# Ternary weights' scales taken out of a feed-forward stage, with two fetchers at its opening and a reordered end of the third sum

## The chip, the cores and the metric

One NeuronCore of a Trainium2 chip runs the whole program. The metric is the time of one execution on the device in microseconds (us), the median of the runs. TensorE multiplies, VectorE and ScalarE do the elementwise work, GpSimd (POOL) issues the indirect transfers, SyncE (SP) the direct ones.

## The reference, cut to what matters

The input is 6250 nodes of 512 features and 100000 edges sorted by target. Four blocks follow one another, each adding to `x` what it computes from the layer-normalised `x`:

```python
x = x + relu(gcn(relu(norm(gcn(ln(x), W1))), W2)) * size_factors   # edges: gather and segment sum
wq = clip(round(wg / scale), -1, 1) * scale   # groups of 128 inputs, scale = mean|wg| + eps
x = x + bitlinear(silu(bitlinear(ln(x), w_gate)) * bitlinear(ln(x), w_up), w_down)   # 512 -> 1408 -> 512
x = x + ln(x) + alpha * (mean_of_neighbours(ln(x)) @ W.T + b)
x = x + switch_of_16_experts(ln(x))          # argmax route, capacity 468
```

A quantized weight is -1, 0 or 1 times the scale of its output row and its group of 128 inputs. There are four such groups in the 512 inputs of gate and up.

## The kernel before, in words

The rows stand in 49 tiles of 128. The stages follow one another behind a barrier: A (degrees, first hidden), B (first sum, all weights quantized), C (second sum and the feed-forward block), D (the third sum with its routing, then the experts).

**Stage B.** `quantize` makes the ternary weights on VectorE, times the scale. TensorE turns them, ScalarE copies them rounded (`wgu[0]`, the high part), VectorE writes the rest (`wgu[1]`, the low part). 320 of the 784 columns of edge messages are not fetched by GpSimd but picked on the chip: `low` (ScalarE) builds a one-hot of the source's lane, `products` multiplies it with `parts`, `select` (VectorE) keeps the right tile. GpSimd fetches the other 464 at the same time (`gather_units`, line 120).

**Stage C.** GpSimd fetches all 784 columns (`msg_c`). The 49 tiles are taken as seven times a group of four and a group of three (`GROUPS`). For each group the 1408 hidden rows come in 11 steps. A step is `gate`, `up` and `down`. In `hidden` (line 1319) gate and up are each 12 products into one bank, `pG` or `pU`: four input groups times high weight by high row, high by low, low by high. ScalarE's `silu` reads `pG` (line 1395), VectorE multiplies with `pU` (line 1488), ScalarE rounds the product into `hT` (line 1402), VectorE writes its low part (line 1491), and `down` of the step before runs behind `up` (line 1344, three products a tile). So TensorE waits for `silu` and for the product of line 1488 of the step before.

The function `groups` holds an order written out by hand, the same for every engine. At the places (step, 0), (step, 1), (step, 2), which come behind gate, up and down, it puts the work for the group ahead (`build`, a one-hot of 20 columns and its split messages, lines 162 to 169 and 1438; `sums`, lines 215 to 225; `layer1`; `stats`; `scale`; `norm`; `turn`) and for the group behind (`residual`, line 1497; its statistics, line 1452; `scale_rows`, a square root on ScalarE that takes a table load; `rows`, lines 1416, 1419 and 1510). Each engine works its queue in this order, and waits where a value is missing:

```python
ahead = {(0, 1): [(part.sums, 0)]} | {(j, 2): [(part.build, j)] for j in range(1, 4)} | {
    (1 + j, 1): [(part.sums, j)] for j in range(1, 4)} | {
    (5, 2): [(part.layer1, 0)], ...
behind = {(1 + j, 0): [(part.rows, j)] for j in range(4)} | {
    (0, 0): [(part.residual, None)],
    (0, 2): [(part.scale_rows, None)]}
```

The eight PSUM banks of stage C are `acc4` (4), `pG`, `pU`, `pB` and a copy of the lane numbers (`tiota`) that the one-hot of line 169 reads.

**Stage D.** GpSimd fetches rows of 1024 half-precision numbers (line 1725), VectorE builds one-hots, TensorE sums (line 1874). The function `third` and its `plan` put the routing of the seven tiles before into this loop: `stats`, `norm`, `turn`, `logits`, `routes`, `cumulate`, `place`, `fill`, `filled`, and `finish`, which scales the rows (line 2066) and stores them. Behind the loop the last two sevens are written out by hand, with the turning of the first expert's weights between them. GpSimd may fetch the experts' rows (line 1735) when the table of indices stands; then 64 expert products follow (line 1969).

Of the kernel before, what the change touches and what calls it, by code (L numbers as in the profile page):

```python
# [4 lines left out]
F32 = mybir.dt.float32  # L5
# [11 lines left out]
P = 128  # L17
# [5 lines left out]
G = 7  # L23
# [23 lines left out]
assert 4 * M * P <= E and 4 * M % V == 0 and M % MB == 0 and 4 * MB == U  # L47
CN = CQ + NT + 1
# [183 lines left out]
def groups(loop, part):  # L232
# [4 lines left out]
    def run(steps, body, g):  # L237
# [10 lines left out]
    ahead = {(0, 1): [(part.sums, 0)]} | {(j, 2): [(part.build, j)] for j in range(1, 4)} | {  # L248
        (1 + j, 1): [(part.sums, j)] for j in range(1, 4)} | {
        (5, 2): [(part.layer1, 0)],  # L250
        (6, 0): [(part.layer1, 1)],
        (6, 1): [(part.layer1, 2)],
        (6, 2): [(part.layer1, 3)],
        (7, 0): [(part.stats, None)],
        (8, 0): [(part.scale, None)],
        (8, 2): [(part.norm, 0), (part.norm, 1)],
        (9, 0): [(part.turn, 0), (part.norm, 2)],
        (9, 1): [(part.turn, 1), (part.norm, 3)],
        (9, 2): [(part.turn, 2)],
        (10, 0): [(part.turn, 3)]}  # L260
# [46 lines left out]
class Part:  # L307


    def __init__(self, gate=nothing, up=nothing, down=nothing, build=nothing, sums=nothing, layer1=nothing,  # L310
                 stats=nothing, scale=nothing, norm=nothing, turn=nothing, residual=nothing, scale_rows=nothing, rows=nothing,
# [4 lines left out]
        self.residual, self.scale_rows, self.rows = residual, scale_rows, rows  # L316
# [3 lines left out]
def program(nc, x, src, dst, node_vec, W1, b1, gamma, beta, W2, b2, w_gate, w_up, w_down,  # L320
            alpha, Wg, bg, switch_w, switch_b, expert_w, expert_b, out):
    with ExitStack() as whole:
# [50 lines left out]
        firsts = sb(convs, "firsts", [P, NT], F32)  # L373
        degroot = sb(convs, "degroot", [P, NT], F32)
# [364 lines left out]
        wgu = [sb(ffn, f"wgu_{n}", [P, 2 * FB, DK, P], F32R) for n in ("hi", "lo")]  # L739
# [10 lines left out]
        with ExitStack() as ctx:  # L750
# [111 lines left out]
            def _(dve):  # L862
                own = Steps(dve, s["dve"])

                def quantize(w, q, n, done):
# [10 lines left out]
                    nc.vector.tensor_tensor(q[0], q[0], bc(scale.unsqueeze(2), full), ALU.mult).then_inc(done, 1)  # L876

                def wide(q):
                    j = q % 2
                    dve.wait_ge(w_in[j], (q // 2 + 1) * 16)  # L880
                    quantize(wraw[:, j], [wq[:, j], under_q[:, 0:DK]], DK, s["wq"])
                    dve.wait_ge(s["wq"], q + 1)

                def wide_rest(q):
                    j, at = q % 2, q // 2 + q % 2 * FB
                    dve.wait_ge(s["hi"], q + 1)
                    nc.vector.tensor_tensor(wgu[1][:, at].rearrange("p a c -> p (a c)"), pW[:, j].rearrange("p a c -> p (a c)"),
# [285 lines left out]
        with ExitStack() as ctx:  # L1173
# [59 lines left out]
            def _(sp):  # L1233
# [15 lines left out]
                for k in range(G):  # L1249
                    load_x(0, k)  # L1250
# [1155 lines left out]
```

## Time and profile before

| what | value |
|---|---|
| median of three runs | 3629.93 us (3611.75 to 3630.06) |
| the profiled execution | 3631.9 us, span 3630.2 us |
| TensorE busy | 2807.3 us (77%), granted clock 0.888 |
| VectorE, ScalarE, GpSimd busy | 1954.0, 1052.7, 2091.4 us |
| gate and up, line 1319, 3696 products | 1182.4 us busy |
| down, line 1344, 1617 products | 417.7 us busy |

The span runs from the first to the last instruction. Busy time of matmuls counts from a modelled start to a modelled end and overlaps the next one's load, so the spacing of starts tells their cost better. Stage C runs from 816.8 to 2277 us, its feed-forward steps from 943.25 to 2263. The clock is the share of full speed that was granted.

### The profile page before, as it was taken

How to read it: one execution, taken by the hardware profiler on the slowest of the kernel's cores; microseconds unless marked ns; L12 is line 12 of the kernel's file. 1: busy time of each engine (PE TensorE's matmuls, PEld its weight loads, DVE VectorE, ACT ScalarE, POOL GpSimd, SP SyncE). 2: the span in 40 equal slices, each digit the busy share in tenths (PEclk: the TensorE clock that was granted, in tenths of full speed). 3: DMA queues.
4: the chain of work that ended last, by engine and by line, in shares of the span. 5: the costliest groups of instructions: out<-in, count | busy, mean ns of one | idle time of the engine just before them, and what ended most of it. 6: DMA issues, size and time to landing. Idle time of an engine off the chain costs nothing. (4 is left out here: it accounts for less than half of the span.)

```text
span 3630.2 us, 57642 instructions
## 1 busy us (share of the span) xinstructions
PE 2807.3 (77%) x16329; PEld 2043.3 (56%) x16330; DVE 1954.0 (54%) x3572; ACT 1052.7 (29%) x1689; POOL 2091.4 (58%) x2187
## 2 busy tenths in 40 slices
PE   6956555210799999999989999577887878788799
PEld 6945544210578777777777878233433434334687
DVE  8788898951354454545454543433344343443576
ACT  3445555000133232323233322201121212223444
POOL 0067777757777777777700000677777777772354
PEclk9677778555799999999999999799999999998799
DMA  3122242002133332333332323677777777784564
GB/s 102 53 64 52 48 102 40 5 6 38 27 94 97 87 99 78 103 79 103 89 102 79 99 84 96 209 221 233 226 236 238 238 237 241 232 243 157 173 209 130
DMA packets 237097, 458.26 MB, mean 126 GB/s; under 512 B 80956, under 2 KB 102700, under 8 KB 236866
## 3 DMA queue, kind: packets, MB, share of 16 engines
q0 software_dynamic: 112384, 235.97, 25.2%
q1 hardware_dynamic: 124482, 219.41, 18.6%
q8 instruction: 121, 1.98, 0.2%
q14 instruction: 110, 0.90, 0.1%
HBM read 388.49 MB, written 73.25 MB: 127 GB/s over the span
## 5 line engine op out<-in xcount | busy, mean ns | idle before, releaser
L120 POOL DMA_INDIRECT msg_c<-hid_rows,srcT x784 | 757.9, 967 | 249.8 <-issue 234.1
L1725 POOL DMA_INDIRECT rows<-xn_rows,srcT x784 | 743.1, 948 | 272.1 <-issue 247.1
L1874 PE MATMUL pV<-rows,oh 128*128 x2240 | 549.1, 392 | 125.6 <-issue 55.6
L120 POOL DMA_INDIRECT msg_b<-hid_rows,srcT x464 | 456.5, 984 | 148.0 <-issue 137.1
L1874 PEld LDWEIGHTS pV<-rows,oh 128*128 x2240 | 222.1, 100 | 437.6 <-issue 263.3
L1344 PE MATMUL acc<-wd,hT 128*128 128x512 f32 x1617 | 417.7, 407 | 2.9 <-issue 1.1
L1319 PE MATMUL pG<-xT,wgu_hi 128*128 128x512 f32 (+1 forms) x1232 | 366.1, 379 | 9.7 <-issue 8.0
L1319 PE MATMUL pU<-xT,wgu_hi 128*128 128x512 f32 (+1 forms) x1232 | 361.4, 375 | 15.2 <-DVE sil L1488 14.9
L1344 PEld LDWEIGHTS acc<-wd,hT 128*128 128x128 f32 x1617 | 308.9, 194 | 78.5 <-issue 14.0
L2182 DVE SCALAR_TENSOR_TENSOR oh<-ids,bases,dstT 128x896 f32 x160 | 184.2, 1151 | 226.7 <-issue 163.5
L2170 DVE TENSOR_TENSOR agg<-agg,pV x161 | 110.2, 685 | 322.6 <-PE pV L1874 322.4
L1708 POOL IOTA bases<- 128x49 f32 x1 | 0.2, 183 | 454.7 <-POOLq L339 454.7
L1319 PEld LDWEIGHTS pG<-xT,wgu_hi 128*128 128x128 f32 x1232 | 228.8, 190 | 52.2 <-issue 20.7
L1319 PEld LDWEIGHTS pU<-xT,wgu_hi 128*128 128x128 f32 x1232 | 227.6, 190 | 52.9 <-issue 25.5
L1109 PE MATMUL pG<-parts,los 128*128 128x200 bf16 x1920 | 219.5, 284 | 37.3 <-ACT los L1077 19.4
L1109 PEld LDWEIGHTS pG<-parts,los 128*128 128x128 bf16 x1920 | 199.3, 113 | 55.8 <-ACT los L1077 27.7
L1319 PE MATMUL pG<-xT,wgu_lo 128*128 128x512 f32 (+1 forms) x616 | 228.0, 370 | 0.0
L1319 PE MATMUL pU<-xT,wgu_lo 128*128 128x512 f32 (+1 forms) x616 | 226.9, 368 | 0.0
L1488 DVE TENSOR_TENSOR sil<-pU,sil 128x512 f32<-128x512 f32 (+1 forms) x154 | 95.8, 622 | 239.1 <-PE pU L1319 229.9
L1902 PE MATMUL pW<-wgT,aT 128*128 128x512 f32 x392 | 187.9, 624 | 34.2 <-DVEq L2205 34.1
L1402 ACT CAST hT<-sil 128x512 fp32r<-128x512 f32 (+1 forms) x154 | 87.2, 567 | 410.3 <-DVE sil L1488 410.3
L1395 ACT ACTIVATE sil<-pG 128x512 f32<-128x512 f32 (+1 forms) x154 | 83.9, 545 | 421.6 <-PE pG L1319 417.7
(383 smaller groups left out, 4434.2 us busy)
## 6 DMA issues: line engine op xcount, KB each, us to landing
wd<-wd_rows SPq DMA_DIRECT2D x154, 512.0 KB, 3.4
we<-in_L_ffn_expert_w SPq DMA_DIRECT2D x16, 1024.0 KB, 8.7
msg_c<-hid_rows,srcT POOLq DMA_INDIRECT x784
x_rows<-xr SPq DMA_DIRECT2D x49, 256.0 KB, 4.2
xn_rows<-pair SPq DMA_DIRECT2D x49, 256.0 KB, 2.1
rows<-xn_rows,srcT POOLq DMA_INDIRECT x784
res<-x_rows SPq DMA_DIRECT2D x49, 256.0 KB
x_rows<-agg SPq DMA_DIRECT2D x49, 256.0 KB, 4.3
```

What stands on the lines that cost most here:

```text
L120: nc.gpsimd.indirect_dma_start(msg[:, c, :], None, table, bass.IndirectOffsetOnAxis(ap=srcT[:, c:c + 1], axis=0)).then_inc(landed[u % 2], 16)
L1109: last = nc.tensor.matmul(into, los[:, g % 2, b, k * P:(k + 1) * P], parts[:, j, b].rearrange("p f h -> p (f h)"), start=(b == 0 and j == ...
L1319: last = nc.tensor.matmul(ps[:, 0:n], w[:, c, :], v[:, c, :], start=(m == 0), stop=(m == len(terms) - 1))
L1344: last = nc.tensor.matmul(acc4[j][:], h, wd[:, slot, w, :], start=(f == 0 and m == 0), stop=(f == FB - 1 and m == 2))
L1395: nc.scalar.activation(sil[:, 0:n], pG[:, 0:n], ACT.Silu).then_inc(s["silu"], 1)
L1402: nc.scalar.copy(hT[:, slot, 0, 0:n], sil[:, 0:n]).then_inc(s["h_hi"], 1)
L1488: nc.vector.tensor_tensor(sil[:, 0:n], pU[:, 0:n], sil[:, 0:n], ALU.mult).then_inc(s["hmul"], 1)
L1725: nc.gpsimd.indirect_dma_start(rows[:, u % RING, c, :], None, xn2_rows, bass.IndirectOffsetOnAxis(ap=srcT[:, u * Q + c:u * Q + c + 1], axi ...
L1874: last = nc.tensor.matmul(pV[:, ds(to, 1), :].rearrange("p a d -> p (a d)"), oh[:, ds(to, 1), c, :].rearrange("p a d -> p (a d)"), rows[:, ...
L1902: nc.tensor.matmul(pW[:], aT[:, k % 2, c, :], wgT[:, c, :], start=(c == 0), stop=False)
L2170: nc.vector.tensor_tensor(at, at, pV[:, ds((v + 1) % 2, 1), :].rearrange("p a b -> p (a b)"), ALU.add).then_inc(s["added"], 1)
L2182: nc.vector.scalar_tensor_tensor(oh[:, ds(v % 2, 1)].rearrange("p a q n -> p (a q) n"), bc(ids.unsqueeze(1), (P, Q, P)), bases[:, ds(tile, ...
```

## The change

In stage C the scale is no longer in the weights. Stage B leaves the even input groups as -1, 0, 1 (exact, so without a low part) and the odd ones times the ratio of the odd group's scale to the even one's. A bank sums one pair of groups with five products, and the pair's scale is applied when the bank is read: ScalarE reads one bank of gate into `gate_sum` (SBUF), VectorE adds the other, `silu` reads the sum; the same for up, with ScalarE on the second bank and VectorE on the first. `pU[1]` is the bank `pG[0]`, so TensorE waits for ScalarE's reading of each before it writes the other. `tiota` moves to SBUF to free its bank. The order by hand is changed. At the opening of stage C the first 32 of 784 columns are picked on the chip as in stage B. In stage D `place` is split in three in the loop, and at the end the weights' turning moves behind the routing, `finish` of the sixth seven moves between the turns, and the last stores wait for the first expert's rows. The core of the diff, with what recurs left out:

```diff
+MC = 8
-    ahead = {(0, 1): [(part.sums, 0)]} | {(j, 2): [(part.build, j)] for j in range(1, 4)} | {
-        (1 + j, 1): [(part.sums, j)] for j in range(1, 4)} | {
-        (5, 2): [(part.layer1, 0)], (6, 0): [(part.layer1, 1)], (6, 1): [(part.layer1, 2)], (6, 2): [(part.layer1, 3)],
-        (7, 0): [(part.stats, None)],
-        (8, 0): [(part.scale, None)],
-        (8, 2): [(part.norm, 0), (part.norm, 1)],
-        (9, 0): [(part.turn, 0), (part.norm, 2)],
-        (9, 1): [(part.turn, 1), (part.norm, 3)],
-        (9, 2): [(part.turn, 2)],
+    ahead = {(0, 1): [(part.sums, 0)], (1, 2): [(part.build, 1)], (4, 2): [(part.sums, 3)]} | {
+        (j, 2): [(part.sums, j - 1), (part.build, j)] for j in (2, 3)} | {
+        (5, 0): [(part.layer1, 0)], (5, 1): [(part.layer1, 1)], (5, 2): [(part.layer1, 2)], (6, 0): [(part.layer1, 3)],
+        (6, 1): [(part.stats, None)],
+        (7, 0): [(part.scale, None)],
+        (7, 2): [(part.norm, 0), (part.norm, 1)],
+        (8, 0): [(part.turn, 0), (part.norm, 2)],
+        (8, 2): [(part.turn, 1), (part.norm, 3)],
+        (9, 1): [(part.turn, 2)],
         (10, 0): [(part.turn, 3)]}
-    behind = {(1 + j, 0): [(part.rows, j)] for j in range(4)} | {
+    behind = {(2 + j, 0): [(part.rows, j)] for j in range(4)} | {
         (0, 0): [(part.residual, None)],
-        (0, 2): [(part.scale_rows, None)]}
+        (0, 2): [(part.stats_rows, None)],
+        (1, 1): [(part.scale_rows, None)]}
...
 # stage B, VectorE, 22 times
-                    nc.vector.tensor_tensor(q[0], q[0], bc(scale.unsqueeze(2), full), ALU.mult).then_inc(done, 1)
+                    own.step(nc.vector.tensor_copy(wscale[:, at, :], even))
+                    own.step(nc.vector.reciprocal(sc[:, 1, 0:DK // 2], even))
+                    own.step(nc.vector.tensor_mul(sc[:, 2, 0:DK // 2], odd, sc[:, 1, 0:DK // 2]))
+                    nc.vector.tensor_tensor(odd_blocks, odd_blocks, bc(sc[:, 2, 0:DK // 2].unsqueeze(2), (P, DK // 2, P)),
+                                            ALU.mult).then_inc(s["wq"], 1)
...
 # stage C
-            pG = pb(ctx, "pG", [P, 4 * P], F32)
-            pU = pb(ctx, "pU", [P, 4 * P], F32)
+            pG = [pb(ctx, f"pGc{e}", [P, 4 * P], F32) for e in range(2)]
+            pU = [pb(ctx, "pU0", [P, 4 * P], F32), pG[0]]
-            tiota = pb(ctx, "tiles_c", [P, 512], F32)[:, 0:P]
+            tiota = sb(ctx, "tiles_c", [P, P], F32)[:]
-                gather_units(nc, pool, hid2_rows, srcT, msg, landed, s["msg"])
+                gather_units(nc, pool, hid2_rows, srcT, msg, landed, s["msg"], 4 * MC // V)
...
 # TensorE
-                    terms = [(w, v, c) for c in range(DK) for w, v in ((hi, x_hi), (hi, x_lo), (lo, x_hi))]
+                    terms = ((hi[:, a, :], x_hi[:, a, :]), (hi[:, a, :], x_lo[:, a, :]), (hi[:, b, :], x_hi[:, b, :]),
+                             (hi[:, b, :], x_lo[:, b, :]), (lo[:, e, :], x_hi[:, b, :]))
...
-                    wait_alone(pe, s["silu"], steps_before(i, g, f) + 1, s["fence_pe"])
-                    hidden(pG, i, g, f, 0).then_inc(s["gate_ps"], 1)
+                    wait_alone(pe, s["up_b"], step + 1, s["fence_pe"])
+                    hidden(pG[0], g, f, 0, 0).then_inc(s["gate_ps"], 1)
+                    wait_alone(pe, s["gate_b"], step + 1, s["fence_pe"])
+                    hidden(pG[1], g, f, 0, 1).then_inc(s["gate_ps"], 1)
...
-                    wait_alone(pe, s["hmul"], steps_before(i, g, f) + 1, s["fence_pe"])
-                    hidden(pU, i, g, f, 1).then_inc(s["up_ps"], 1)
+                    wait_alone(pe, s["up_a"], step + 1, s["fence_pe"])
+                    hidden(pU[0], g, f, 1, 0).then_inc(s["up_ps"], 1)
+                    wait_alone(pe, s["gate_a"], step + 1, s["fence_pe"])
+                    hidden(pU[1], g, f, 1, 1).then_inc(s["up_ps"], 1)
 # ScalarE, gate and up
+                    act.wait_ge(s["silu"], step + 1)
+                    act.wait_ge(s["gate_ps"], 2 * step + 1)
+                    nc.scalar.activation(gate_sum[:, 0:n], pG[0][:, 0:n], ACT.Identity, scale=wscale[:, f, 0:1]).then_inc(s["gate_a"], 1)
                     act.wait_ge(s["h_lo"], step + 1)
-                    act.wait_ge(s["gate_ps"], step + 1)
-                    nc.scalar.activation(sil[:, 0:n], pG[:, 0:n], ACT.Silu).then_inc(s["silu"], 1)
+                    act.wait_ge(s["gate_b"], step + 2)
+                    nc.scalar.activation(sil[:, 0:n], gate_sum[:, 0:n], ACT.Silu).then_inc(s["silu"], 1)
...
+                    act.wait_ge(s["hmul"], step + 1)
+                    act.wait_ge(s["up_ps"], 2 * step + 2)
+                    nc.scalar.activation(up_sum[:, 0:n], pU[1][:, 0:n], ACT.Identity, scale=wscale[:, FB + f, 1:2]).then_inc(s["up_b"], 1)
                     act.wait_ge(s["hmul"], step + 2)
 # VectorE, gate and up
+                    dve.wait_ge(s["gate_ps"], 2 * step + 2)
+                    dve.wait_ge(s["gate_a"], step + 1)
+                    nc.vector.scalar_tensor_tensor(gate_sum[:, 0:n], pG[1][:, 0:n], wscale[:, f, 1:2], gate_sum[:, 0:n],
+                                                   ALU.mult, ALU.add).then_inc(s["gate_b"], 1)
...
+                    dve.wait_ge(s["up_b"], step + 2)
+                    nc.vector.scalar_tensor_tensor(up_sum[:, 0:n], pU[0][:, 0:n], wscale[:, FB + f, 0:1], up_sum[:, 0:n],
+                                                   ALU.mult, ALU.add).then_inc(s["up_a"], 1)
+                    dve.wait_ge(s["up_a"], step + 2)
                     dve.wait_ge(s["silu"], step + 2)
-                    dve.wait_ge(s["up_ps"], step + 1)
-                    nc.vector.tensor_tensor(sil[:, 0:n], pU[:, 0:n], sil[:, 0:n], ALU.mult).then_inc(s["hmul"], 1)
+                    nc.vector.tensor_tensor(sil[:, 0:n], up_sum[:, 0:n], sil[:, 0:n], ALU.mult).then_inc(s["hmul"], 1)
...
 # stage D, the loop's plan
-                    (1, 0): (("place", 0),),
-                    (1, 1): (("finish", 0), ("fill", 0)), (2, 0): (("finish", 1), ("filled", 0)),
+                    (1, 0): (("token", 0),),
+                    (1, 1): (("place", 0),),
+                    (2, 0): (("map", 0),),
+                    (2, 1): (("finish", 0), ("fill", 0)), (3, 0): (("finish", 1), ("filled", 0)),
...
 # stage D's end: TensorE, then SyncE
-                turn_weights(0, 0)
-                turn_weights(0, 1)
                 turn(G - 1, 0)
...
                 cumulate(G - 1, None)
+                turn_weights(0, 0)
+                turn_weights(0, 1)
                 fill(G - 1, None)
...
+                for k in range(G):
+                    finish(G - 2, k)
                 place(G - 1, None)
-                for i in range(G - 2, G):
-                    for k in range(G):
-                        finish(i, k)
+                sp.wait_ge(er_in[0][ET - 1], 16)
+                for k in range(G):
+                    finish(G - 1, k)
```

## Rows read from the trace of the kernel before

**Rows 1.** Windows (us; length; busy by engine, TensorE's clock, DMA): opening, two groups.

```profile
811.00:943.25 132.25, 17.02 (x136) 7.58 (x137) 32.40 (x66) 9.29 (x17) 95.83 (x101) 0.50 0.16 29
1325.41:1428.92 103.51, 100.43 (x498) 79.01 (x499) 42.31 (x83) 29.05 (x46) 77.27 (x81) 0.98 0.31 81
1428.92:1517.30 88.38, 81.38 (x500) 71.54 (x498) 48.31 (x98) 30.06 (x52) 67.36 (x70) 0.96 0.39 104
```

**Rows 2.** Timeline of TensorE (start us, us): products of a step, four tiles, then three.

```profile
1366.33 0.63 PE L1319 MATMUL pU<-xT,wgu_hi 128*128 128x512 f32 x2
...
1369.13 2.91 PE L1344 MATMUL acc<-wd,hT 128*128 128x512 f32 x12
...
1495.49 0.51 PE L1319 MATMUL pU<-xT,wgu_hi 128*128 128x384 f32 x2
...
1497.57 2.24 PE L1344 MATMUL acc<-wd,hT 128*128 128x512 f32 x9
```

**Rows 3.** Timeline of ScalarE in a group of three tiles, from a table load on.

```profile
1438.95 1.28 ACT L1407 ACT_TABLE_LOAD   x1
...
1441.77 0.49 ACT L1395 ACTIVATE sil<-pG 128x384 f32<-128x384 f32 x1
1442.15 0.80 ACT L1416 ACTIVATE xn<-xr,small 128x512 f32<-128x512 f32 x1
1442.99 0.62 ACT L1419 CAST pair<-xn 128x512 f16<-128x512 f32 x1
```

**Rows 4.** Timeline of VectorE in the same group: the low part, twice running.

```profile
1445.45 0.59 DVE L1491 TENSOR_TENSOR hT<-sil,hT 128x384 fp32r<-128x384 f32 x1 [0.65 <-ACT hT L1402]
...
1453.93 0.56 DVE L1491 TENSOR_TENSOR hT<-sil,hT 128x384 fp32r<-128x384 f32 x1 [0.65 <-ACT hT L1402]
```

**Rows 5.** Timeline of VectorE where that group opens: residual, statistics, first product.

```profile
1431.71 2.48 DVE L1497 TENSOR_TENSOR xr<-xr,acc 128x512 f32<-128x512 f32 x4
...
1437.67 0.56 DVE L1488 TENSOR_TENSOR sil<-pU,sil 128x384 f32<-128x384 f32 x1 [0.23 <-DVE small L1458]
```

**Rows 6.** Lines by form of the feed-forward stage: one of VectorE's, one of ScalarE's (mean ns after busy).

```profile
L1446 DVE SCALAR_TENSOR_TENSOR xr<-xn,small,xr 128x512 f32<-128x512 f32 x45 | 33.9, 754 | 73.7 <-ACT xn L1371 73.5
L1371 ACT ACTIVATE xn<-pB,dinv 128x512 f32<-128x512 f32 x45 | 30.9, 687 | 44.5 <-PE pB L1303 44.5
```

**Rows 7.** The gather's line by tile (min/median/max ns), and the fourth tile's first operation.

```profile
L120 POOL DMA_INDIRECT msg_c<-hid_rows,srcT x784: 939/944/1465, 817.5 to 1823.7; - x196
...
908.93 0.24 DVE L162 CAST mstage<-msg_c 128x160 bf16 x1 [15.22 <-POOLq L116]
```

**Rows 8.** Timeline of stage B: the parts' copies, and two selections one after the other.

```profile
189.62 5.98 DVE L936 COPY parts<-own 128x400 bf16<-128x400 bf16 x3 [1.82 <-PEq L339]
...
563.22 1.42 DVE L906 SCALAR_TENSOR_TENSOR masked<-iota,hiT,pG 128x200 f32<-128x200 f32 x4
...
566.02 1.42 DVE L906 SCALAR_TENSOR_TENSOR masked<-iota,hiT,pG 128x200 f32<-128x200 f32 x4 [0.20 <-PE pG L1109]
```

**Rows 9.** Timeline, VectorE and GpSimd side by side, at two places of the opening.

```profile
910.10 2.82 DVE L169 TENSOR_TENSOR onehot<-tiles_c,dstT 128x2560 bf16<-128x2560 f32 x1
...
911.31 0.94 POOL L120 DMA_INDIRECT msg_c<-hid_rows,srcT  x1 [0.30 <-issue]
...
917.24 0.75 DVE L1446 SCALAR_TENSOR_TENSOR xr<-xn,small,xr 128x512 f32<-128x512 f32 x1 [3.77 <-ACT xn L1371]
917.55 1.26 POOL L120 DMA_INDIRECT msg_c<-hid_rows,srcT  x1 [0.30 <-issue]
```

**Rows 10.** Timeline at the third sum's end: the last stores, the first expert's rows.

```profile
3372.35 8.55 SPq L1790 DMA_DIRECT2D out<-agg  x14
...
3380.66 0.94 POOL L1735 DMA_INDIRECT er<-x_rows,index  x1 [84.70 <-DMA out<-agg]
...
3388.80 0.81 ACT L2082 ACTIVATE xe<-er 128x512 f32<-128x512 f32 x1 [12.14 <-DMA er<-x_rows,index]
```

**Rows 11.** Waits between 2290 and 3300 us: GpSimd for its ring.

```profile
POOL rows L1725 <- DVEq L2188: 10.4, 10, 2.8
```

More of the change, by code:

```diff
@@ L310, in __init__ @@
     def __init__(self, gate=nothing, up=nothing, down=nothing, build=nothing, sums=nothing, layer1=nothing,
-                 stats=nothing, scale=nothing, norm=nothing, turn=nothing, residual=nothing, scale_rows=nothing, rows=nothing,
+                 stats=nothing, scale=nothing, norm=nothing, turn=nothing, residual=nothing, stats_rows=nothing, scale_rows=nothing,
+                 rows=nothing,
                  enter=nothing, leave=nothing):
@@ L1250, in _ @@
                     load_x(0, k)
+                for g in range(LR, MC):
+                    low(g)
                 def gate(i, g, f):
@@ L1277, in _, with products @@
             def _(pe):
-                for n in ("used", "silu", "hmul", "xT_lo"):
+                for n in ("used", "silu", "hmul", "xT_lo", "gate_b", "up_a", "up_b"):
                     pe.sem_inc(s[n], 1)
                 pe.sem_inc(s["down"], 2)
+                def products(g):
+                    pe.wait_ge(s["ohs"], g + 1)
+                    if g >= 2:
+                        pe.wait_ge(s["masked"], g - 1)
+                    for k in range(4):
+                        into = acc4[g % 2 * 2 + k // 2][:, k % 2 * H * HT:(k % 2 + 1) * H * HT]
+                        for b in range(2):
+                            for j in range(3):
+                                last = nc.tensor.matmul(into, los[:, g % 2, b, k * P:(k + 1) * P], parts[:, j, b].rearrange("p f h -> p (f h)"),
+                                                        start=(b == 0 and j == 0), stop=(b == 1 and j == 2))
+                    last.then_inc(s["prod"], 1)
+                pe.wait_ge(s["parts"], 1)
+                for g in range(MC):
+                    products(g)
                 pe.wait_ge(s["small_in"], SMALL_IN)
@@ L1792, in _ @@
                 sp.wait_ge(s["bg3"], 1)
-                third(sp.Fori, ((1, load), (0, None), (-2, keep), (0, None)), *plan(place=place, finish=finish),
+                third(sp.Fori, ((1, load), (0, None), (-2, keep), (0, None)), *plan(token=place, finish=finish),
                       lambda i: None, lambda: None)
@@ L2332, in _ @@
                 dve.sem_inc(s["indexed"], 1)
+                for c in range(DK):
+                    weights_rest(0, c)
                 rows_rest(*experts[0])
```

171 lines of the change are left out of this document (123 added, 48 removed).

## The prediction

> **What bounds the kernel now.** I read the windows first. In stage C, once the products run, TensorE is busy 100.4 of 103.5 us in a group of four tiles and 81.4 of 88.4 in a group of three, at a clock of 0.98 and 0.96; VectorE is busy half as long [rows 1]. So TensorE sets the pace there, most surely in the group of four. The opening is another case: 132.3 us in which TensorE is busy 17 and GpSimd 96 [rows 1]. Then I read the timelines of one step, since a change that takes work from TensorE and gives it to two engines with strict queues is decided by waits, and not by shares.
>
> **TensorE's saving.** Twelve products of 512 columns take 1366.33 to 1369.13, 0.233 us each; of 384 columns 1495.49 to 1497.57, 0.173 each [rows 2]. Four of 24 go per step: 0.93 us and 0.69. Over 77 steps of each kind that is 72 + 53 = 125 us, the most that this part can give. A step of three tiles falls from 6.2 to 5.5 us.
>
> **What each step gains on the other engines.** ScalarE gets two readings of a bank, VectorE two readings with a sum. The nearest rows are a scaled ScalarE reading of 512 columns from PSUM, 0.687, and VectorE's scale-and-add, 0.754 [rows 6]; for 384 columns I take 0.56 and 0.61, bounds 0.49 (the silu) [rows 3] and 0.69 for the first, 0.55 and 0.75 for the second. In busy time all this fits. But it joins two chains that ran side by side. Before, `silu` waited only for TensorE and for the low part of the step before, so it and the two ScalarE operations of `rows` could run while VectorE built a one-hot. Now `silu(f)` waits for VectorE's second reading of gate, which stands in VectorE's queue behind that one-hot, and ScalarE's reading of up stands behind `silu` and `rows`. TensorE needs that reading before it may write `pG[0]` for the next step.
>
> **One step with a one-hot and a row, three tiles.** Before, low part to low part is 1445.45 to 1453.93, 8.48 us [rows 4]. After it the following lie in a line, with about 0.05 a hop: VectorE's gate reading 0.66; silu, row and its half-precision copy, 0.38 + 0.84 + 0.52 by their starts [rows 3]; ScalarE's up reading 0.61; VectorE's 0.71. The row's low part on VectorE (0.61) now lies beside ScalarE's reading. 8.48 - 0.61 + 3.7 = 11.6 us. TensorE's own work there is 5.5 and 0.7 for the sums, so it waits. For four tiles the same sum gives 12.3 us against 8.1 of work. There are three such steps in a group of three tiles and two in a group of four.
>
> **The start of a group of three,** counted from its first product. The one-hot of the step before ends at 3.1; gate's reading 3.7; the residual, 2.48 [rows 5], 6.2; up's reading 6.8; product and low part 8.6; the statistics, 3.45 between residual and product [rows 5], now stand behind this step: 12.05. Gate, silu and both readings of up: 14.4. Product, rounding, then table load and root (1.28 [rows 3] and 0.2): 17.0; the scales 1.65: 18.7; the one-hot, some 6.15 from the end of the low part: 24.9; gate's reading 25.5; the load of the silu's table, 1.28, which I place behind that wait: 26.8; silu, row, readings, product: the third low part starts at 31.1. Before it started at 1453.93 - 1428.92 = 25.0 [rows 1, 4]. So +6.1. Two more periods at 11.6 instead of 8.48 add 6.2. The rest of the group took 88.4 - 42.0 = 46.4 before. After, TensorE has 40.4 us of work from there on (six steps of 5.54, four convolutions and four turns, the last down), and walking the queues leaves 9.5 of waits: the second convolution behind the row's two operations 1.7, the root and its table load 2.2, the first turn behind `norm` 1.7, later turns and gate readings 2.7, the last down 1.2. It begins 2.0 before the low part: 47.9, +1.5. **A group of three grows by 14 us.** The reordering (sums a place later, rows a step later) gives the one-hot its time, and in exchange puts statistics and scales in line before it.
>
> **A group of four** has more slack: the same walk gives 105.5 for 103.5, **+2**. The first group, without rows and residual, gains 6. The last has no one-hots and its gain of 7.6 goes into its start: 0. Stage C's products: 6 x 14 + 6 x 2 - 6 + 0 = **+90 us**. Where a queue's slack was misjudged by a third of these waits, each group moves by 4 and 3: bounds +50 and +130.
>
> **The opening.** GpSimd starts at 817.5, and the fourth tile, which needs 72 columns, is built at 908.93; a column takes (1823.7 - 817.5) / 784 = 1.28 us over the whole gather, nearly 1.25 undisturbed [rows 7]. With 32 columns picked on the chip 40 remain, 40 us less. The picking must be done by then: parts 5.98 us, then a selection each 2.8 us [rows 8], the first at half clock, so eight are done near 851, and three tiles at 5 us each bring us to 866, before the 869 at which the columns have come. It is not the later one, but only by 3 us; the small transfers of the stage go out behind the first four lane loads, some 2 us later, and are wanted much later. VectorE's three one-hots now read two operands in SBUF. A one-hot with one operand in PSUM left GpSimd's call beside it at 0.94, while an operation with both in SBUF had one at 1.26 [rows 9]. In proportion that is 1.2 us a one-hot; nothing and all of 2.82 are the bounds, and as GpSimd is at work three quarters of the time I take 2.1. **-34 us**, bounds -40 and -28. In the Trainium skill ("SBUF — State Buffer", "SBUF: two separate sides") the port pair that these two engines share is locked for a whole instruction; by that the term would be -31.5, and the trace agrees in direction with 1.26 against 0.94.
>
> **Stage B** gets three small operations 22 times and two half-size ones in place of whole: near zero, behind GpSimd's fetching, which ends the stage; uncovered it costs some 6 us.
>
> **The third sum.** In the loop `place` no longer stops VectorE for one long stretch; GpSimd's waits for its ring there are 10.4 us [rows 11], which bounds the gain; I take 5. At the end the root comes ahead of the weights' copies (about 5 us) and two turnings leave the turns' line (2 us). The first gather is issued at 3380.66 and its rows arrive by 3388.80, with 14 stores of 8.55 us sent just before [rows 10]; seven of them now wait for it: 4 us. But `finish` shares ScalarE with the turns, and the weights' second half now ends close to the rows' arrival. **-11** for the end, bounds -18 and +3. Together -16.
>
> **Sum.** +90 - 34 - 16 = +40. The execution shown took 3631.9 (span 3630.2) and stands 2.0 over the median, so 3672 for it and 3670 for the median. A change under 0.5% (18 us) can't be told from none here.
>
> **Rivals.**
> 1. *The chain hides under the columns' spare time: faster.* If the steps with a one-hot keep their 8.48 us, because the silu and row overlap more than I walked, 17 of 22 steps bring their saving: 14 us a pair of groups, 98 in all. Chain ends cost 14 x 1.3 = 18, and the six starts their 6: -44. With opening and end: 3536; without the late starts 3500. For: TensorE idles only 3 to 7 us a group now. Against: the order of the queues, and that 8.48 is already over TensorE's 6.9. It decides from a period of some 9 us. Chance 0.33.
> 2. *The pauses bring the clock down: slower still.* Pauses of 2 to 8 us recur four times in a group; the group of three, with the longer waits, already stands at 0.96 against 0.98 [rows 1], and the opening, mostly idle, at 0.50. If each long pause leaves 2 us of products at half speed, 1 us is lost each: some 24, so 3694. Chance 0.12.
> 3. *The split buys nothing:* readings and saving cancel in stage C, within some 20 of today, and only the ends count: 3620 to 3640. Chance 0.12.
> The forecast's mechanism has 0.43.
>
> **Numbers.** Forecast 3670; its own range from the bounds is 3630 to 3715. Both signs are likely, so the range for 8 in 10 reaches to rival 1's middle and rival 2: 3530 to 3715. Faster by over 0.5%: rival 1 and a little of the rest, 0.34; within: 0.14; slower: 0.52.
>
> **What would show it.** After the change line 1319 has 3080 products and some 190 us less busy time, unless the clock falls. Right, if TensorE's idle time in a group of three is 20 to 30 us, ended by ScalarE's reading of up or VectorE's gate reading, low parts stand 11 to 12 us apart in the steps with a one-hot, and a group of three takes some 102 us. Wrong, if they stand under 9 apart, or a group of three takes under 88. The opening is right if the first product comes near 909, wrong if VectorE's selections end after 860. The end is right if the first expert's rows arrive some 10 us nearer to the loop's end.

## The result, and the profile after

The changed kernel takes 3686.55 us (median of ten runs, 3673.77 to 3694.39) against 3629.99 (ten runs). The ratio of their means is 1.0168 with a 95% interval of 1.0144 to 1.0192: slower by 1.7%. The medians differ by 56.6 us, where +40 us, 1.1%, was forecast. The execution profiled has a span of 3687.3 us, 57.1 more than that of before.

To see where the 57 us are, I cut both spans at the same four marks: the first call of stage C's gather, the first feed-forward product, the first gather of the third sum, and its last. The differences are those of the unrounded marks.

| us | before | after | difference | forecast |
|---|---|---|---|---|
| to stage C's gather | 817.5 | 816.1 | -1.3 | 0 |
| opening, to the first product | 125.8 | 91.8 | -33.9 | -34 |
| products, to the third sum's gather | 1337.7 | 1441.7 | +104.0 | +90 |
| the third sum's gather | 1014.1 | 1012.0 | -2.1 | -5 |
| from its last call to the end | 335.2 | 325.6 | -9.5 | -11 |

The windows of the opening, of a group of four and of a group of three, with the columns of [rows 1]:

```profile
811.00:907.97 96.97, 37.41 (x328) 26.44 (x329) 56.38 (x106) 30.65 (x49) 72.13 (x70) 0.61 0.24 47
1323.70:1428.14 104.44, 92.84 (x454) 71.80 (x455) 57.23 (x105) 43.33 (x68) 80.98 (x78) 0.95 0.30 78
1428.14:1532.56 104.42, 80.12 (x457) 68.24 (x455) 63.63 (x120) 41.73 (x74) 79.46 (x74) 0.90 0.34 94
```

TensorE idles 11.6 us in the group of four and 24.3 in the group of three; before it was 3.1, and 7.0 [rows 1] with 2.2 more of pause at the loop's turn, which that window leaves out. Both groups now take the same time, though one has a third more columns: TensorE no longer sets the pace in the group of three, and not alone in the group of four (e5 below). Its granted clock fell, too, from 0.96 to 0.90 in the group of three.

One step of a group of three with a one-hot and a row, between the rows of two gate readings (TensorE, VectorE and ScalarE of the timeline):

```profile
1453.05 0.62 DVE L1599 SCALAR_TENSOR_TENSOR gate_sum<-pGc,wscale,gate_sum 128x384 f32<-128x384 f32 x1 [0.20 <-DVE tiles_c L1549]
1453.70 0.52 ACT L1480 ACTIVATE sil<-gate_sum 128x384 f32<-128x384 f32 x1 [6.91 <-DVE gate_sum L1599]
1454.13 0.80 ACT L1504 ACTIVATE xn<-xr,small 128x512 f32<-128x512 f32 x1
1454.96 0.62 ACT L1507 CAST pair<-xn 128x512 f16<-128x512 f32 x1
1455.49 0.57 ACT L1486 ACTIVATE up_sum<-pGc,wscale 128x384 f32<-128x384 f32 x1
...
1456.21 1.62 PE L1377 MATMUL pGc<-xT,wgu_hi 128*128 128x384 f32 x4 [3.20 <-ACT up_sum L1486]
1456.22 0.61 DVE L1605 SCALAR_TENSOR_TENSOR up_sum<-pU,wscale,up_sum 128x384 f32<-128x384 f32 x1
...
1456.87 0.56 DVE L1609 TENSOR_TENSOR sil<-up_sum,sil 128x384 f32<-128x384 f32 x1
...
1458.08 0.56 DVE L1612 TENSOR_TENSOR hT<-sil,hT 128x384 fp32r<-128x384 f32 x1 [0.65 <-ACT hT L1490]
...
1460.86 2.82 DVE L171 TENSOR_TENSOR onehot<-tiles_c,dstT 128x2560 bf16<-128x2560 f32 x1
...
1460.93 0.87 PE L1377 MATMUL pGc<-xT,wgu_hi 128*128 128x384 f32 x4
...
1464.36 0.62 DVE L1599 SCALAR_TENSOR_TENSOR gate_sum<-pGc,wscale,gate_sum 128x384 f32<-128x384 f32 x1 [0.20 <-DVE tiles_c L1549]
```

This is the line that was forecast: gate reading, silu, the row's two operations, ScalarE's up reading, VectorE's, product, low part, one-hot, and the next gate reading 11.31 us after the first. TensorE waits 3.20 us for ScalarE's reading of up. Its next four products take 1.62 us, at a granted clock of 0.51 from 1456.21 to 1460.75; later in the step, at 1.00, four take 0.87. Over the whole program, who waited for whom (us, times, longest):

```profile
ACT sil L1480 <- DVE gate_sum L1599: 394.4, 137, 11.6
...
PE pGc L1377 <- ACT up_sum L1486: 135.6, 66, 4.7
```

Before, the silu waited 417.7 us for TensorE and for nothing else of weight. Now it waits 394.4 for VectorE, and TensorE, behind it, 135.6 for the reading.

In the opening the fourth tile's first operation starts 57.5 us after the gather's first call, against 91.5 [rows 7], with the one-hot before it, GpSimd's call beside that one, and the first of the expert's rows at the end:

```profile
862.35 2.82 DVE L171 TENSOR_TENSOR onehot<-tiles_c,dstT 128x2560 bf16<-128x2560 f32 x1
862.71 3.28 POOL L122 DMA_INDIRECT msg_c<-hid_rows,srcT  x1 [0.30 <-issue]
...
873.67 0.25 DVE L164 CAST mstage<-msg_c 128x160 bf16 x1 [1.80 <-POOLq L118]
...
3442.12 0.94 POOL L1860 DMA_INDIRECT er<-x_rows,index  x1 [79.47 <-DVEq L2461]
...
3445.55 0.81 ACT L2210 ACTIVATE xe<-er 128x512 f32<-128x512 f32 x1 [0.80 <-DMA er<-x_rows,index]
```

GpSimd's call beside the one-hot took 3.28 us where it took 0.94 with the lane numbers in PSUM [rows 9]. The same holds all through the gather: in 36 of the 49 one-hots a call starts while the one-hot runs, it takes 2.42 to 3.40 us, and it ends 0.8 us behind the one-hot's end each time, whenever it began. Before, such calls took 0.94 or 0.95 us in 36 of 36. The one-hot takes 2.82 us in both kernels. At the end the expert's rows are there 3.43 us after the call; before it was 8.14 [rows 10].

### The profile page after: what moved, and what is told of

Read it like the earlier page. It is cut to its first block and busy times, and to the rows that moved or that the text cites. A ratio compares the mean times of both kernels' runs of the same rounds, so it can differ in the third digit from the quotient of the medians.

```text
span 3687.3 us, 58312 instructions
## 1 busy us (share of the span) xinstructions
PE 2768.7 (75%) x15905; PEld 1991.8 (54%) x15906; DVE 2181.5 (59%) x3990; ACT 1255.8 (34%) x2029; POOL 2138.5 (58%) x2157
## 5 line engine op out<-in xcount | busy, mean ns | idle before, releaser
L122 POOL DMA_INDIRECT msg_c<-hid_rows,srcT x752 | 805.0, 1070 | 239.8 <-issue 224.9
L1377 PE MATMUL pGc<-xT,wgu_hi 128*128 128x384 f32 (+1 forms) x1848 | 514.7, 404 | 160.6 <-ACT up_sum L1486 135.6
L1377 PEld LDWEIGHTS pGc<-xT,wgu_hi 128*128 128x128 f32 x1848 | 367.4, 208 | 234.8 <-issue 192.3
L1408 PE MATMUL acc<-wd,hT 128*128 128x512 f32 x1617 | 402.3, 396 | 16.2 <-DVE hT L1612 16.2
L1480 ACT ACTIVATE sil<-gate_sum 128x512 f32<-128x512 f32 (+1 forms) x154 | 89.2, 579 | 394.6 <-DVE gate_sum L1599 394.4
L2152 ACT ACTIVATE wg<-agg,invdeg 128x512 f32 (+1 forms) x49 | 35.3, 721 | 541.0 <-DVEq L111 541.0
L2096 PE MATMUL pY<-weT,erT 128*128 128x512 f32 (+1 forms) x768 | 193.3, 401 | 0.0
L1377 PE MATMUL pGc<-xT,wgu_lo 128*128 128x512 f32 (+1 forms) x462 | 180.4, 391 | 0.0
L1605 DVE SCALAR_TENSOR_TENSOR up_sum<-pU,wscale,up_sum 128x512 f32<-128x512 f32 (+1 forms) x154 | 105.1, 683 | 113.1 <-ACT up_sum L1486 110.1
L1377 PE MATMUL pU<-xT,wgu_hi 128*128 128x512 f32 (+1 forms) x616 | 171.1, 402 | 0.0
```

Source lines behind the costliest of these rows:

```text
L122: nc.gpsimd.indirect_dma_start(msg[:, c, :], None, table, bass.IndirectOffsetOnAxis(ap=srcT[:, c:c + 1], axis=0)).then_inc(landed[u % 2], 16)
L1377: last = nc.tensor.matmul(ps[:, 0:n], w, v, start=(m == 0), stop=(m == len(terms) - 1))
L1408: last = nc.tensor.matmul(acc4[j][:], h, wd[:, slot, w, :], start=(f == 0 and m == 0), stop=(f == FB - 1 and m == 2))
L1480: nc.scalar.activation(sil[:, 0:n], gate_sum[:, 0:n], ACT.Silu).then_inc(s["silu"], 1)
L1605: nc.vector.scalar_tensor_tensor(up_sum[:, 0:n], pU[0][:, 0:n], wscale[:, FB + f, 0:1], up_sum[:, 0:n], ALU.mult, ALU.add).then_inc(s["up_ ...
L2096: last = nc.tensor.matmul(pY[f % 2][0:n, :], erT[:, f % 2, j, c, 0:n], weT[:, e % 2, k, c, :], start=(j, k, c) == terms[0], stop=(j, k, c) ...
```

## The experiments

Twelve kernels were run. Stage B's gather begins at 174 to 192 us in their traces, though the code ahead of it hardly differs, and the ten executions of before span 3608.84 to 3633.71 us. So a difference below some 15 us is read from the marks of the traces, counted from stage C's gather, and not from the medians. Each mark is from one execution. All of them, with the two known kernels (groups: the ninth and tenth of the fourteen, with the pause at the loop's turn; opening and products as in the first table; us):

| kernel | ratio to before (95%) | opening | products | group of four | group of three |
|---|---|---|---|---|---|
| before | 1 | 125.8 | 1337.7 | 101.6 | 89.7 |
| changed | 1.0168 (1.0144 to 1.0192) | 91.8 | 1441.7 | 104.5 | 104.5 |
| e1 | 0.9891 (0.9870 to 0.9911) | 91.8 | 1334.7 | 101.9 | 89.3 |
| e2 | 1.0286 (1.0261 to 1.0310) | 130.4 | 1439.4 | 104.5 | 104.8 |
| e3 | 1.0050 (1.0028 to 1.0072) | 130.1 | 1338.9 | 102.0 | 90.2 |
| e4 | 1.0211 (1.0175 to 1.0247) | 91.8 | 1449.4 | 106.8 | 103.3 |
| e5 | 1.0350 (1.0309 to 1.0391) | 92.2 | 1494.6 | 110.5 | 105.9 |
| e6 | 0.9977 (0.9957 to 0.9997) | 92.3 | 1364.8 | 99.6 | 98.4 |
| e7 | 0.9845 (0.9803 to 0.9886) | 92.4 | 1316.7 | 96.6 | 92.3 |
| e8 | 0.9864 (0.9825 to 0.9902) | 91.9 | 1317.0 | 95.9 | 93.7 |
| e9 | 0.9969 (0.9950 to 0.9988) | 92.2 | 1362.8 | 100.6 | 97.4 |
| e10 | 0.9980 (0.9961 to 0.9999) | 92.4 | 1377.7 | 103.1 | 94.5 |
| e11 | 0.9994 (0.9978 to 1.0009) | 92.3 | 1377.4 | 102.4 | 95.8 |
| e12 | 0.9890 (0.9856 to 0.9924) | 92.4 | 1340.7 | 96.5 | 97.8 |

**e1, the ends alone.** The diff without all that concerns gate, up, their scales, `groups` and `tiota`.

> The kernel before with the change's opening (32 columns picked on the chip) and its third sum with the new end, and without the feed-forward change; the lane numbers stay in PSUM. Theory (the parts add up as the two traces put them: opening -34, third sum's loop -2, its end -10): 3584 us, first feed-forward product near 909, first expert product some 10 us nearer to the loop's last gather. Rival (the ends gain only because the slower stage C gives their transfers and queues time): 3600 or more. Rival (the opening is better with the lane numbers in PSUM, since GpSimd isn't slowed there): 3580.

3581.57 us, 1.1% faster than before. The parts add up: opening, products as before (1334.7), and 325.6 from the third sum's last call on. The lane numbers' place made no difference to the opening's length (91.8 here, with them in PSUM, and in the changed kernel).

**e2, the feed-forward change alone.** The diff without `MC`, `products`, `select`, `low` and stage D.

> The feed-forward change alone: pairs of input groups in two banks, scales at the reading, the new order by hand, the lane numbers in SBUF; opening and third sum as before. Theory (waits in the steps with a one-hot, independent of the ends): groups of three tiles 102 to 104.5 us, of four 104 to 105, sum +104 against the kernel before, plus some 6 in the opening because three one-hots now slow GpSimd's gather: 3740. Rival (a part of the +104 comes from the ends, since GpSimd's gather is 32 columns ahead or behind): 3700 to 3720, or over 3755.

3725.93 us. The products take 1439.4 us, as in the changed kernel (1441.7), and the opening 4.7 more than before. So the loss is the feed-forward change's own and is whole without the ends.

**e3, the lane numbers alone.**

```diff
-            tiota = pb(ctx, "tiles_c", [P, 512], F32)[:, 0:P]
+            tiota = sb(ctx, "tiles_c", [P, P], F32)[:]
```

> The kernel before with one edit: the lane numbers that the one-hot reads lie in SBUF instead of PSUM. Theory: VectorE's one-hot keeps its 2.82 us, GpSimd's calls beside it wait for it, so stage C's gather takes some 1.38 us a column instead of 1.28 and ends near 1900 instead of 1824, which is hidden but for the opening: +4 to +8 in the opening, groups as before, 3636. Rival (the one-hot itself, 43 of them beside the products, is what grew the steps): groups longer by 1 us or more each, 3650 or more.

The gather's line of this kernel (min, median and max ns, first and last start):

```profile
L120 POOL DMA_INDIRECT msg_c<-hid_rows,srcT x784: 938/944/3305, 816.3 to 1889.7; - x196
```

A column takes (1889.7 - 816.3) / 784 = 1.37 us; it was 1.28 [rows 7]. The one edit is enough to hold up the calls: 37 of them start beside a one-hot, and all end 0.8 us behind it. Opening +4.3, the products +1.2 in all: the one-hot itself is not what lengthened the steps. In the first group the third one-hot waits 8.81 us for its columns, where it waited 5.13, and that group is 3.6 us longer. The trace's span is 3.8 over that of before; the ratio says +0.3 to +0.7%, 10 to 26 us, and what of that is more than the traces show stays open.

**e4, the old order by hand** in the changed kernel, all else as it is.

> The changed kernel with the old order by hand (rows at steps 1 to 4, statistics right behind the residual, scales behind down of step 0, sums behind up, layer1, norm and turns one place later); all else as changed. Theory (the two readings of each bank stand in line with the one-hot, whatever the order): groups of three stay over 100 us; walking the queues, the fifth low part comes at 54.4 us after the group's start instead of 52.7 and the turns come closer to the group's end, +2 to +5 a pair of groups: about 3707. Rival (the reordering, not the readings, is what costs): groups of three fall towards 92, 3640 or less.

3694.05 us. Products +7.7 against the changed kernel (groups of four +2, of three -1). So the reordering was not what cost; the size was below the +20 us I expected.

**e5, 24 products again:** the changed kernel, with the odd group's low weights added twice, so the hidden rows are others.

```diff
-                             (hi[:, b, :], x_lo[:, b, :]), (lo[:, e, :], x_hi[:, b, :]))
+                             (hi[:, b, :], x_lo[:, b, :]), (lo[:, e, :], x_hi[:, b, :]), (lo[:, e, :], x_hi[:, b, :]))
```

> The changed kernel with six products in a bank instead of five, so 24 a step as before (the low weight's product of the odd group is added twice, so the hidden rows differ). Theory (TensorE waits through the steps with a one-hot and a row, and there four products fit into its pauses): groups of three +2 to +3 of 7.6, groups of four +5 of 10.2, first and last group +7: some +55, 3740. Rival (the saving had arrived whole and the readings cost 230 us on top): +125, 3810. Rival (nothing of it had arrived): within 10 of the changed kernel.

3745.39 us, products +53. Of the 125 us of work that the change takes from TensorE, 53 arrive; the rest lies in pauses. The groups of four grew by 5 on average, those of three by 2, and the steps with a one-hot and a row in a group of three not at all. The times between low parts (us, the sixth group of each):

```
changed  7.7 14.5 11.3 11.3  8.6  8.6 10.3  7.2  5.3  6.5
e5       7.9 14.7 11.3 11.3  8.7  9.3 10.3  7.2  5.8  7.2
```

Turned round: with TensorE's work unchanged, the two banks and their readings, with the new order and the lane numbers in SBUF, would cost 1494.6 - 1337.7 = 157 us.

**e6, the one-hot behind gate's reading.** In `groups` (and the row behind it at these places):

```diff
-    ahead = {(0, 1): [(part.sums, 0)], (1, 2): [(part.build, 1)], (4, 2): [(part.sums, 3)]} | {
-        (j, 2): [(part.sums, j - 1), (part.build, j)] for j in (2, 3)} | {
+    ahead = {(0, 1): [(part.sums, 0)], (4, 2): [(part.sums, 3)]} | {
+        (1 + j, 0): [(part.build, j)] for j in (1, 2, 3)} | {(j, 2): [(part.sums, j - 1)] for j in (2, 3)} | {
```

> The changed kernel with the one-hots of tiles 1 to 3 placed behind gate's reading of steps 2 to 4 instead of behind down of steps 1 to 3, and the row behind them. Theory (what makes a step 11.3 is the line one-hot, gate reading, silu, row, up readings, product): now silu, row and ScalarE's reading lie beside the one-hot, and the line is VectorE's alone: one-hot's block 6.15, row 0.6, up reading 0.65, product 0.6, rounding 0.55, low part 0.6, gate reading 0.65: some 10.0. Groups of three -3 to -4, of four -2 to -3: 3650. Rival (the step is bound by something else: TensorE's lower clock after pauses, or VectorE's time in sum): steps stay at 11.

3614.04 us. In the groups of three the steps with one-hot and row fall to 9.6 to 10.6 us, the one with the scales from 14.5 to 12.0. Products -77, twice what I expected; why so much more stays open.

**e7, up's reading before the silu,** one edit on ScalarE:

```diff
# gate
                     nc.scalar.activation(gate_sum[:, 0:n], pG[0][:, 0:n], ACT.Identity, scale=wscale[:, f, 0:1]).then_inc(s["gate_a"], 1)
-                    act.wait_ge(s["h_lo"], step + 1)
-                    act.wait_ge(s["gate_b"], step + 2)
-                    nc.scalar.activation(sil[:, 0:n], gate_sum[:, 0:n], ACT.Silu).then_inc(s["silu"], 1)
# up
                     nc.scalar.activation(up_sum[:, 0:n], pU[1][:, 0:n], ACT.Identity, scale=wscale[:, FB + f, 1:2]).then_inc(s["up_b"], 1)
+                    act.wait_ge(s["h_lo"], step + 1)
+                    act.wait_ge(s["gate_b"], step + 2)
+                    nc.scalar.activation(sil[:, 0:n], gate_sum[:, 0:n], ACT.Silu).then_inc(s["silu"], 1)
```

> The changed kernel with one edit on ScalarE: it reads up's second bank before the silu instead of behind it. Theory (TensorE waits for this reading, which stood behind silu and row, which stood behind VectorE's gate reading, which stood behind the one-hot): TensorE may go on with the next gate during the one-hot, and VectorE's up reading may follow its gate reading at once, so a step with one-hot and row falls from 11.3 to some 10.1 and the one with the scales from 14.6 to some 13.3; groups of three -4 to -5, of four -3: 3640. Rival (TensorE's speed in these steps decides): no change.

3566.02 us: 1.5% faster than before, 3.2% faster than the changed kernel (0.9845 / 1.0168 = 0.968). Products -125. The same kind of step as above, in this kernel:

```profile
1410.21 0.58 ACT L1477 ACTIVATE gate_sum<-pGc,wscale 128x384 f32<-128x384 f32 x1
...
1410.68 0.81 ACT L1504 ACTIVATE xn<-xr,small 128x512 f32<-128x512 f32 x1
...
1411.52 0.62 ACT L1507 CAST pair<-xn 128x512 f16<-128x512 f32 x1
...
1413.03 2.82 DVE L171 TENSOR_TENSOR onehot<-tiles_c,dstT 128x2560 bf16<-128x2560 f32 x1
...
1413.34 0.58 ACT L1483 ACTIVATE up_sum<-pGc,wscale 128x384 f32<-128x384 f32 x1 [1.20 <-PE pGc L1377]
...
1416.53 0.62 DVE L1599 SCALAR_TENSOR_TENSOR gate_sum<-pGc,wscale,gate_sum 128x384 f32<-128x384 f32 x1 [0.20 <-DVE tiles_c L1549]
1417.06 0.68 DVE L1633 TENSOR_TENSOR pair<-xn,pair 128x512 f16<-128x512 f32 x1
1417.18 0.53 ACT L1486 ACTIVATE sil<-gate_sum 128x384 f32<-128x384 f32 x1 [3.26 <-DVE gate_sum L1599]
```

The row now runs ahead of the one-hot and the reading beside it; behind it only the silu is left, and a step takes 9.27 us. From the lines of this kernel, what ended the idle time of the products into `pG` (gate, and the second bank of up):

```profile
L1377 PE MATMUL pGc<-xT,wgu_hi 128*128 128x384 f32 (+1 forms) x1848 | 488.3, 388 | 44.6 <-ACT gate_sum L1477 26.6 <-issue 9.6 <-ACT up_sum L1483 5.0
```

TensorE's 135.6 us behind ScalarE's up reading are 5.0. The times between low parts tell why I had expected only a third of the gain (us, the sixth group of each, three tiles):

```
changed  7.7 14.5 11.3 11.3  8.6  8.6 10.3  7.2  5.3  6.5
e7       6.6 12.6  9.3  9.3  6.3  8.6  8.0  7.3  6.1  6.5
```

I had reckoned with the three steps that have a one-hot, and with 1.2 us each; they gained 1.9 to 2.0. But the silu stood at the head of ScalarE's queue in other steps too, waiting for VectorE, with norms, turns' copies and the layer's activations behind it: there three gained 1.1 to 2.3 us, and one lost 0.8.

**e8, e6 and e7 together.**

> The two edits of the runs before together. Theory: VectorE's own line (9.9 to 10.0 us: one-hot's block, row, two readings, product, low part, with ScalarE's rounding between) is the floor of such a step, so the two do not add up: within 10 us of the better of them, about 3640, and so still slower than the kernel without the feed-forward change, whose steps take 8.4. Rival (the engines' waits for one another still matter): a further 20 us or more.

3568.58 us, products 1317.0, as e7: they do not add up. But the level of both, and with it "still slower than the kernel without the feed-forward change", was a miss: my floor of 9.9 us for a step was too high, e7 reaches 9.3.

**e9, the silu behind the row, but ahead of up's reading:** the three lines of e7, put at the head of ScalarE's `up`.

> The changed kernel with the silu moved behind the row's two ScalarE operations but still ahead of up's reading. It parts the two things that the swap of e7 did at once. Theory (the row stood in line, 0.84 + 0.52 us, and now lies beside the one-hot; up's reading stays behind the wait for gate's): steps with one-hot and row fall from 11.3 to 10.0, the step with the scales by 1.3, other steps stay as changed; groups of three 99.5, groups of four 101 to 102: 40 us of the 125 that e7 gained, 3646. Rival (the row is nearly all of it): 3590 or less. Rival (the row is nothing of it, all is up's reading): 3680 or more.

3614.61 us, products -79 of e7's -125, where I expected -40. Steps with one-hot and row 9.8 instead of 11.3, as expected; again the rest is in steps without a one-hot (10.3 to 8.2, 7.2 to 5.8). So letting ScalarE's other work behind gate go ahead of the waiting silu is worth 79, and after that up's reading ahead of it another 46. The reading alone ahead of the silu, with the row still behind it, was not run.

**e10, e7 with 24 products.**

> e7 (up's reading first) with 24 products a step instead of 20, beside e5, which put them into the changed kernel and cost 53 us in its trace. Theory (with up's reading first TensorE sets the pace in the steps without a one-hot, so the saving now arrives there): groups of three +5 of 7.6, of four +8 of 10.2, first and last group +8: +90 against e7, 3656. Rival (VectorE's line sets the pace nearly everywhere): +50 as in the changed kernel, 3615.

3619.30 us, products +61 against e7, where I expected +90: hardly more than the +53 in the changed kernel, and nearer to the rival. Groups of four +6, of three +2. The windows of e7 and of e10, a group of four and one of three each:

```profile
1286.32:1383.24 96.92, 91.34 (x455) 70.32 (x456) 57.11 (x105) 43.41 (x68) 74.45 (x71) 0.98 0.32 85
1383.24:1477.01 93.77, 76.92 (x457) 65.19 (x455) 63.67 (x120) 41.70 (x74) 71.76 (x68) 0.95 0.38 103
```

```profile
1299.33:1402.43 103.10, 100.61 (x499) 78.76 (x499) 56.59 (x104) 43.44 (x68) 79.31 (x79) 0.98 0.31 78
1402.43:1497.44 95.01, 81.48 (x501) 70.51 (x499) 63.39 (x120) 41.79 (x74) 71.24 (x67) 0.98 0.37 103
```

In e7 TensorE still idles 16.9 us in the group of three, and its steps with a one-hot stay at 9.3 us with 20 products or 24. Half of TensorE's saving arrives, most of it in the groups of four.

**e11, e7 with the old order by hand.**

> e7 with the old order by hand. In the changed kernel the old order cost 8 us of stage C's products (groups of four +2, of three -1). Theory (the order matters little beside ScalarE's queue): within 12 us of e7, rather above it, 3574. Rival (with up's reading first the rows' earlier place, steps 1 to 4, costs or gives more): 20 us or more either way.

A miss: 3623.92 us, products +61 against e7, where the old order cost 8 in the changed kernel. The old order's first low part comes at 11.0 us of the group instead of 7.8, with the statistics ahead of up's reading, and its last steps are longer (8.4 and 9.7 for 6.5 and 7.9). Both are so in e4 too. But there the old order made up for it in other steps, which the silu's place had left long: in a group of three 8.6 fell to 5.6 and 10.3 to 9.4. In e7 the same two steps are short already, 6.3 and 8.0, and the old order makes them 6.9 and 9.4. The order was good, and the silu's place hid it.

**e12, e7 with the fourth tile's one-hot a step later.**

> e7 with the fourth tile's one-hot a step later (behind down of step 4), its sums and the layer's four products, statistics, scales and turns half a step to a step later. In e7 a step with one-hot and row takes 9.3 us, VectorE's own line, for some 6 of TensorE's work, and the step behind them takes 6.3, TensorE's. Theory (a one-hot put where TensorE has more of its own to do gives back part of it): groups of three from 93 to 90 or 91, of four as they are: 3550. Rival (the later turns then end the group): no gain or a loss of a few us a group.

A miss too: 3592.57 us, products +24 against e7, the group of three 97.8 for 92.3. The step that lost the fourth tile's one-hot gained 5 us (9.3 to 4.4), and the one that has it now lost 3 (6.3 to 9.5). The sums and the layer's products, now behind it, made a step of 12.5 to 13.7 out of 8.6.

## Why the prediction was right, and where it was off

**The mechanism** of the feed-forward stage was the one walked: what TensorE saves is lost behind ScalarE's reading of up, which stands behind the silu, which stands behind VectorE's gate reading, which stands behind the one-hot. Forecast period 11.6 us, measured 11.3; forecast start of a group of three 31.1 (to its third low part), measured 29.9; groups of three +14 each, measured +14.3 on average (103.5 for 89.1), 86 us together. That the chain decides, and not TensorE's or VectorE's load, is shown by e7: the same instructions, one of them elsewhere in its queue, and 125 us are gone.

**The terms that were mis-sized.** Products +104 instead of +90. Six groups of four gave +2.8 each, not +2. The last group gave +1.8, not 0. The first was to gain 6 and gained 0.8: I had priced GpSimd's slower calls for the opening alone. In the first group, too, VectorE waits for columns, 6.11 us at the third one-hot, the row first below. In e1, with the same opening and the lane numbers in PSUM, the same operation waits 0.64, the row second. So some 5.5 us of this group are the slower calls'; this is worked out from the two traces, since no run has the feed-forward change with the lane numbers in PSUM.

```profile
941.41 0.25 DVE L164 CAST mstage<-msg_c 128x160 bf16 x1 [6.11 <-POOLq L118]
```

```profile
923.25 0.24 DVE L164 CAST mstage<-msg_c 128x160 bf16 x1 [0.64 <-issue]
```

In the start of a group of three the silu's table load was placed behind the wait for the gate reading; it runs ahead of it, at 1445.51, and the silu starts at 1453.70:

```profile
1443.52 1.28 ACT L1495 ACT_TABLE_LOAD   x1
...
1445.51 1.28 ACT L1480 ACT_TABLE_LOAD   x1
```

This is about the 1.2 us by which the start was too long. The rest of the group took 51.9 where 47.9 was forecast, 2.2 of it the pause at the loop's turn that the window of [rows 1] leaves out: too short by some 2. Start and periods together were too long by as much, so that the errors cancelled: that the group of three came out at +14.3 for +14 is in part luck.

**The opening** came out at -33.9 for -34, but not for its reason; this is luck. Its term had 40 us less 6 for the slowed calls. e1 has unslowed calls and the same 91.8 us. In e1 the fourth tile starts 57.4 us after the gather's first call, with its columns there, and in the changed kernel 57.5, after 1.80 us of waiting for them. VectorE takes 6.0 us a tile, not 5, and its selections end at 853.48 us, not near 851. Between the fourth and the fifth it waits 7.03 us for TensorE, which waits for ScalarE, and ScalarE for the fifth load of lanes, which the walk had left out:

```profile
836.78 1.33 ACT L1422 ACTIVATE far_c<-lo_c,lanes_c 128x512 bf16<-128x512 bf16 x2 [6.32 <-DMA lo_c<-lo_rows]
...
843.39 1.42 DVE L1524 SCALAR_TENSOR_TENSOR masked_c<-iota,early_hi,acc 128x200 f32<-128x200 f32 x4 [7.03 <-PE acc L1331]
```

So the two limits that I put 3 us apart are level, and VectorE's is the bound in e1. That an earlier fifth load would shorten the opening was not tried.

**The port rule.** I took 2.1 us a one-hot, three quarters of its 2.82. The trace of after has the call at 3.28 us instead of 0.94, 2.3 more. In e3 the opening grew by 4.3 us with three one-hots in it, 1.4 each, and the whole gather by (1.37 - 1.28) x 16 = 1.4 us for each tile's sixteen columns. So 2.1 was too much. The Trainium skill ("SBUF — State Buffer", "SBUF: two separate sides") has the pair locked for the whole instruction. The traces agree: the call started at 862.71 and ended at 865.99, 0.82 us behind the one-hot's end at 865.17, and all 36 such calls ended 0.8 us behind theirs.

**The third sum's loop.** -2 for -5, and not by the way that was forecast: GpSimd's waits for its ring, 10.4 us before [rows 11], were to fall and were 15.3. In e1 they did fall, to 3.8, with a third sum of 1007.8 us for 1014.1; in the other kernels with the new loop it took 1010.7 to 1015.6. What decides between them stays open.

**The end.** -9.5 for -11. The rows' wait behind the stores went from 8.14 to 3.43 us, -4.7 where 4 was reckoned; the index stands 5.2 us sooner after the last gather (80.41 for 85.65), where 7 was.

**The rivals.** That the chain hides fell with the 11.3. That the clock falls was half right: 0.96 went to 0.90 in a group of three, and the products behind a pause took 1.62 us for four, at a granted clock of 0.51. But the last gate product of that step started at 1459.22 and the last of up at 1461.63, while VectorE, held by its one-hot, read gate only at 1464.36. e5 bears on it too: four more products a step left the steps with a one-hot and a row at 11.3 us, so TensorE has time to spare in them. No run takes the clock alone away, so that it cost nothing is argued from these, not shown. That readings and saving cancel is nearly what e10 against e1 says of the better order, 43 us of cost without the saving and 18 of gain with it, but not of this one. 'Some 190 us less busy' for line 1319 came from its 1182.4 us, and that is a sum of four groups of products which overlap one another. Counted once, in the window of the products, line 1319 is busy 813.0 us and its successor 754.5, 58.5 less: under the 125 expected at a full clock.

**What beats both.** e7 has all of the change and one ScalarE instruction moved: 0.9845 of before. e1, without the feed-forward part, has 0.9891; the intervals overlap. In the traces e7's products take 18 us less than e1's, and that is all that is left, in the best order found, of 125 us saved on TensorE.

## What to carry to other kernels

When an operation is split into readings by two engines, look for the instruction that frees the bank, and put it ahead of any that waits for the other engine. A strict queue makes a wait at its head the wait of everybody behind it, in steps that have no long operation as well. Judge an order by hand only together with the queue orders inside a step: the new order was worth 8 us with the silu first and 61 with the reading first.

## What was not expected

- One instruction moved in one queue was worth 125 us, of which 79 come from the work that it no longer holds up, and 46 on top from the bank that is read sooner (e7, e9).
- Taking 4 of 24 products away is worth 53 us in a kernel bound by a chain and 61 in one where TensorE sets the pace of more steps again, not 125 (e5, e10).
- With the lane numbers in SBUF a gather that is behind VectorE's needs in the opening stays late into the first group: 8.81 us of waiting for 5.13 (e3). The opening alone does not show it.
- A GpSimd call that begins beside the one-hot, with both operands of the one-hot in SBUF, ends 0.8 us behind it, however early it began (36 of 36 in the changed kernel, 37 of 37 in e3). With one operand in PSUM it takes its usual 0.94 us.
